# A gated transformer stack on eight cores: the cosine's source for even items, the orders of VectorE, and heads laid out by array quadrant

## The chip, the cores and the metric

One Trainium2 chip, eight cores in two dies of four. The kernel runs as one program on all eight; two cores share one batch of the input. The time is that of the slowest core, in microseconds of device time. Before the change three runs gave 488.02, 488.18 and 488.2 us; the median is 488.18 us.

## What is computed

Two things are computed from the normalised input and multiplied: a plain attention (called layer 0 here), and a stack of six layers, each with local attention and a gated feed-forward. The change lies in the local attention of the stack:

```python
q, k, v = jnp.split(x @ Wqkv, 3, -1)              # 16 heads of 64
q = l2norm(q) * qs;  k = l2norm(k) * ksc
q = q * cos * scale + rotate_half(q) * sin * scale
k = k * cos * inv + rotate_half(k) * sin * inv
out = local_attention(q, k, v)                     # windows of 32 tokens, each sees itself and the one before
x = out @ Wo + x
x = ffn_layer(shift_tokens(x), ...) + x            # layer norm, W1, a * gelu(gate), W2
```

All data are float32. The norms of q and k are not divided out before the scores: the sum of squares of each head and token is made by TensorE, its inverse root is taken, and the scores are multiplied by it afterwards.

## The kernel before, in words

Activations lie with channels on partitions and tokens along the free axis. Each layer is cut into two **parts** (windows `layer` to 7, then 8 to 13) and each part into two **items** of eight heads, so 24 items: an even item is the first half of the heads of a part, an odd item the second. Each engine runs a hand-written order (`ORDER`, line 60) of steps, four strings for the item number modulo 4; `in_order` (line 251) walks it. A step in slot i may belong to item i+1, so the rotation of an **even** item is done in the second and the fourth string, that of an **odd** item in the first and the third.

Steps of one item, with the names of the order:

- PE: `Qa Qb Ka Kb` project q and k (lines 406 and 416) into the PSUM regions bQ and bK; `Va Vb` (line 426) put the values into bQ, so they must wait until q has been read out of it; `Na Nb` (line 440) make the sums of squares in bK; `S0 S1` (line 453) the scores of the heads of parity p; `O0a` to `O1b` (line 471) the outputs; `Ya Yb` the output projection (line 499); `C A H0 H1 H2 D` layer norm and feed-forward.
- ACT: `q k` scale the projections into SBUF (`project`, line 746, line 753 in the profile), `sq sk` square them (line 761), `E0 E1` exponentials (776), `v` the values (718), `r` the roots (809 and 813).
- DVE: `cq ck` multiply by the cosine (`cosine`, line 974): ck reads SBUF (line 985, TENSOR_TENSOR), cq reads q straight from bQ in PSUM (line 982). `hq hk` swap halves (993), `n` steps of the norms' chain (`norms`, line 995: transpose at 1000, line 1006, three small ops in `polish` at 918, 921 and 924, rows at 1012), `w0 w1` weigh the scores (1023, 1026), `t0 t1` transpose the probabilities (1033), `T0 T1` the outputs (1053), `d` the layer norm's deviations (1082 to 1091), `y z` the residuals, `G0` to `G2` the gated hidden units.
- POOL: `uq uk` multiply by the sine (1259), `jq jk` add both parts (1268), `n0 n1` normalise outputs (1287), `W` the outer product of the norms' inverses (1278). `w0` needs W.
- SP: loads; the next layer's weights are fetched piece by piece behind waits on the present one (`weights`, line 291).

A value matmul uses tiles of 128 rows by 32 columns of the array, four side by side. A score matmul uses 64 rows by 32 columns: two tiles on the upper rows and two on the lower. A sum of squares uses 128 rows by 64 columns, two side by side. Each float32 matmul stands as two records in the profile. Lines of PE's instructions all read L377, the helper `mm`.

```python
def value(i, half):
    pe.wait_ge(q_ev, i + 1); pe.wait_ge(sq_ok[0], i + 1); pe.wait_ge(cos_ok[0], i + 1)
def norms(i, t):
    for p in range(2):
        for pp in range(2):
            o = mm(bK[64 * pp:64 * pp + 64, 0:n], sums_to[2 * t + p], ...)
def cosine(i, t):
    v.wait_ge((sq_ok[0], k_ev)[t], i + 1)
```

Of the kernel before, what the change touches and what calls it, by code (L numbers as in the profile page):

```python
# [15 lines left out]
PAIRS = INNER // 128  # L16
W = 32
# [24 lines left out]
GP = PAIRS // 2  # L42
MAXW = 8
MAXT = MAXW * W
# [23 lines left out]
         "G g0 g1 g2 X Z E0 q sq k sk E1 v r k+ sk+ q+ sq+ E0+"),  # L68
    DVE=("T1 w0 cq w1 y t0 t1 hq hk d d d d n n ck s s T0+ G0+ n n n n",
# [3 lines left out]
    POOL=("n0 n1 uq uk jq jk n0+ W",  # L73
# [13 lines left out]
def gated_stack_kernel(nc, x, wq0, wl0, wk0, wv0, vec0, wog0, qkv, wo, par, w1, w2,  # L87
# [5 lines left out]
    with ctx:  # L93
# [9 lines left out]
        centre = const_sb[:, 128:256]  # L103
        sums_to = [const_sb[:, 515 - c:579 - c] for c in range(4)]
        eps = sb("eps", [128, 1])
# [82 lines left out]
        def sems(name, n=2):  # L188
# [23 lines left out]
            sem(n) for n in ("c_mm", "c_sq", "var_mm", "var_ln", "var_ex", "vr", "xn_ok", "hb_mm", "hb_ok"))  # L212
        ss_ln, ss_ex, mean_ok = (sem(n) for n in ("ss_ln", "ss_ex", "mean_ok"))
        h_mm, g_ok, h_ok, z_mm, z_add = sems("h_mm", HN), sems("g_ok", HN), sems("h_ok", HN), sem("z_mm"), sem("z_add")
# [56 lines left out]
        def _(sp):  # L271
# [8 lines left out]
            def projections(layer):  # L280
                k = layer % 2
                sp.dma_start(slab[:, k], qkv[PAIRS * layer:PAIRS * layer + PAIRS].rearrange("k p a c -> p k a c")).then_inc(ld_qkv[k], 16)

            def rest(layer):
                k = layer % 2
                sp.dma_start(wo_sb[:, k], wo[PAIRS * layer:PAIRS * layer + PAIRS].rearrange("k p c -> p k c")).then_inc(ld_wo[k], 16)
                sp.dma_start(w1_sb[:, k], w1[layer]).then_inc(ld_w[k], 16)
                sp.dma_start(w2_sb[:, k, 0:HT, :], w2[layer, 0:HT * 128].rearrange("(j p) n -> p j n", p=128)).then_inc(ld_w[k], 16)
                sp.dma_start(w2_sb[0:TAIL, k, HT, :], w2[layer, HT * 128:HID]).then_inc(ld_w[k], 16)

            def weights(layer):
# [6 lines left out]
                def projected(a):  # L298
                    half = slice(PAIRS // 2 * a, PAIRS // 2 * a + PAIRS // 2)
                    sp.dma_start(wo_sb[:, k, half], wo[PAIRS * layer:PAIRS * layer + PAIRS].rearrange("k p c -> p k c")[:, half]).then_inc(ld_wo[k], 16)  # L300

# [17 lines left out]
                put_out(first + 2)  # L319
                projected(0)  # L320
                scored(first + 3)
                projected(1)
                if layer >= 2:
# [51 lines left out]
        def _(pe):  # L375
# [30 lines left out]
            def query(i, half):  # L406
                part, g, _, ka, _, e = place(i)
                layer, n = part // 2, (e - ka) * W
                inputs(part, g)
                need(pe, v_ev, i)  # L410
                for k in range(2 * half, 2 * half + 2):
                    o = mm(bQ[:, MAXT * k:MAXT * k + n], slab[:, layer % 2, GP * g + k, 0, :], xa[:, W * ka:W * e])
                if half:
                    o.then_inc(q_mm, 1)

            def key(i, half):
                part, g, _, ka, _, e = place(i)
                n = (e - ka) * W
                inputs(part, g)
                need(pe, ss_tr, i)  # L420
                for k in range(2 * half, 2 * half + 2):
                    o = mm(bK[:, MAXT * k:MAXT * k + n], slab[:, part // 2 % 2, GP * g + k, 1, :], xa[:, W * ka:W * e])
                if half:
                    o.then_inc(k_mm, 1)

            def value(i, half):
                part, g, _, ka, _, e = place(i)
                pe.wait_ge(q_ev, i + 1)
                pe.wait_ge(sq_ok[0], i + 1)
                pe.wait_ge(cos_ok[0], i + 1)  # L430
                for w in halves(ka, e, half):
                    for pp in range(2):
                        for hh in range(2):
                            r = 64 * pp + 32 * hh
                            o = mm(bQ[r:r + 32, 128 * (w - ka):128 * (w - ka) + 128].rearrange("p (k c) -> p k c", k=2),
                                   xa[:, W * w:W * w + W], slab[:, part // 2 % 2, GP * g + pp:GP * g + GP:2, 2, 64 * hh:64 * hh + 64])
                if half:
                    o.then_inc(v_mm, 1)

            def norms(i, t):  # L440
                part, g, _, ka, _, e = place(i)
                n = (e - ka) * W
                pe.wait_ge(k_ev, i + 1)
                for k in range(2):
                    pe.wait_ge(sq_ok[k], i + 1)
                for p in range(2):
                    for pp in range(2):
                        o = mm(bK[64 * pp:64 * pp + 64, 0:n], sums_to[2 * t + p], (sqq, sqk)[t][:, 2 * p + pp, 0:n],
                               start=t + p == 0, stop=t + p == 2)
                if t:  # L450
                    o.then_inc(ss_mm, 1)

            def scores(i, p):
# [6 lines left out]
                for w in range(qa, e):  # L460
                    n = W if w == ka and part % 2 == 0 else 2 * W
                    c = 64 * (w - qa) + 64
                    for pp in range(2):
                        for hh in range(2):
                            r, q = slice(64 * hh, 64 * hh + 64), 64 * pp + 32 * hh
                            o = mm(bank(4 + p)[q:q + 32, c - n:c], qr[par][r, 2 * p + pp, W * (w - ka):W * (w - ka) + W],
                                   kr[g][r, 2 * p + pp, W * w + W - n:W * w + W],
                                   start=False, stop=True, skip_group_check=True)
                o.then_inc(s_mm, 1)
# [29 lines left out]
            def out_project(part, half):  # L499
                _, qa, e = windows(part)  # L500
                n, layer = (e - qa) * W, part // 2
                if part % 2 == 0:
                    pe.wait_ge(ld_wo[layer % 2], 32 * (layer // 2) + (32 if layer % 2 else 16))
                need(pe, h_ok[2], part)
# [211 lines left out]
        def _(act):  # L716
# [163 lines left out]
        def _(v):  # L880
# [105 lines left out]

# [418 lines left out]
```

## Time and profile before

| what | value |
|---|---|
| median of three runs | 488.18 us |
| the profiled execution's own time | 488.58 us |
| its span (slowest core, core 5) | 486.8 us |
| spans of the eight cores | 480.4 to 486.8 us |
| busy: PE, weight loads, DVE, ACT, POOL | 85%, 66%, 72%, 56%, 52% |
| matmul records | 8903 |

The profile is of one execution on the slowest core. Busy shares are unions of an engine's instructions over the whole span; the idle time in front of an instruction is put down to whichever instruction released it last. PE's records give the starts as measured; matmuls overlap and their ends are modelled. Layer 0 takes the first 90 us or so, the stack the rest.

### The profile page before, as it was taken

To read this page: it belongs to the slowest core of one execution; us is meant where nothing else is said; L and a number is where in the kernel's file an instruction comes from. 1 tells how busy PE (TensorE), PEld (TensorE's weight loads), DVE (VectorE), ACT (ScalarE), POOL (GpSimd) and SP (SyncE) were. 2 spreads that over 40 slices of the span, in tenths; PEclk is the share of its full clock that TensorE was granted. 3 is DMA by queue.
4 is the path that set the end of the run, shared out by engine and by line. 5 is a ranking of instruction groups with operands and counts; after the bars stand their busy time and mean duration, and the time that the engine had idled before them with its cause. 6 is when DMAs were issued, how large, how long until landed. Compare 5 with 4: busy or idle time off the path is not lost.

```text
span 486.8 us, 20948 instructions; the slowest of 8 cores (480.4 to 486.8 us)
## 1 busy us (share of the span) xinstructions
PE 415.1 (85%) x8903; PEld 319.2 (66%) x8903; DVE 352.3 (72%) x870; ACT 272.0 (56%) x824; POOL 254.0 (52%) x183
## 2 busy tenths in 40 slices
PE   2786897887998989998989979889798897889885
PEld 1464322666876868877777768777677776777663
DVE  5549764485896994896878968779776787767843
ACT  3130357636557656657566675566745566475533
POOL 6353001455855854855738657377562766447520
PEclk9978589997999997999999999999999999999999
DMA  6763000011111111111111121111211112000000
GB/s 143 213 122 109 2 1 3 18 36 30 42 42 52 35 36 34 36 40 54 51 35 36 36 75 51 36 35 36 73 53 34 36 36 76 17 3 3 3 4 12
DMA packets 20268, 21.74 MB, mean 45 GB/s; under 512 B 2033, under 2 KB 18720, under 8 KB 20128
## 3 DMA queue, kind: packets, MB, share of 16 engines
q1 hardware_dynamic: 19960, 19.74, 14.6%
q8 instruction: 71, 1.16, 1.0%
q10 hardware_dynamic: 216, 0.66, 0.7%
q14 instruction: 21, 0.17, 0.1%
HBM read 18.67 MB, written 0.52 MB: 39 GB/s over the span
## 4 chain that ended last, share of the span: by engine, by line
PE 38%; DVE 26%; issue 14%; ACT 11%; POOL 7%; DMA 1%; ACTq 1%; SPq 0%; DVEq 0%; POOLq 0%
PE PS L377 38%; ACT temps L776 7%; POOL weights L1278 4%; DVE temps L993 3%; DVE qr L982 2%; POOL kr L1268 2%; DVE mx L1211 2%; ACT temps L761 2%; DVE root_t L918 2%; DVE temps L1033 2%; DVE temps L1023 2%; DVE kr L985 1%; DVE low L1026 1%; POOL qr L1268 1%; DVE ss_t L1000 1%
## 5 line engine op out<-in xcount | busy, mean ns | idle before, releaser
L1259 POOL TENSOR_TENSOR temps<-temps,rot_sb 128x768 f32<-128x768 f32 (+5 forms) x48 | 83.3, 1754 | 65.3 <-ACT temps L753 65.3
L776 ACT ACTIVATE temps<-temps,low 128x64 f32<-128x64 f32 x256 | 85.8, 340 | 39.9 <-DVE low L1026 39.8
L377 PE MATMUL PS<-xa,slab 128*128 128x192 f32 (+5 forms) x384 | 75.3, 348 | 6.2 <-DVE xa L1060 3.1
L377 PE MATMUL PS<-V,temps 32*32 32x64 f32 x4064 | 70.9, 216 | 5.8 <-DVE temps L1033 3.6
L377 PEld LDWEIGHTS PS<-V,temps 32*32 32x32 f32 x4064 | 60.0, 105 | 20.9 <-issue 11.5
L753 ACT ACTIVATE temps<-PS,par_all 128x768 f32<-128x768 f32 (+5 forms) x48 | 42.0, 874 | 56.4 <-PE PS L377 53.7
L377 PEld LDWEIGHTS PS<-xa,slab 128*128 128x128 f32 x384 | 64.5, 202 | 12.0 <-issue 8.6
L1268 POOL TENSOR_TENSOR kr<-kr,temps 128x768 f32<-128x768 f32 (+5 forms) x24 | 41.8, 1743 | 43.1 <-DVE kr L985 35.9
L1268 POOL TENSOR_TENSOR qr<-qr,temps 128x768 f32<-128x768 f32 (+5 forms) x24 | 42.9, 1788 | 26.9 <-DVE temps L993 26.8
L377 PE MATMUL PS<-slab,xa 128*32 128x128 f32 x1104 | 36.8, 283 | 16.7 <-DVE qr L982 16.7
L776 ACT ACTIVATION_READ_ACCUMULATOR temps<-temps,low 128x1 f32 x256 | 49.0, 191 | 0.0
L1278 POOL TENSOR_TENSOR weights<-rk_row,rn 128x768 f32<-128x768 f32 (+4 forms) x24 | 31.9, 1331 | 30.6 <-DVE rk_row L1012 30.6
L993 DVE STREAM_SHUFFLE temps<-temps 128x768 f32<-128x768 f32 (+5 forms) x48 | 46.9, 1001 | 0.0
L1287 POOL TENSOR_TENSOR oT<-oT,rd_row 128x384 f32<-128x384 f32 (+4 forms) x48 | 43.1, 908 | 5.8 <-DVE rd_row L1045 5.5
L982 DVE SCALAR_TENSOR_TENSOR qr<-PS,par_all,rot_sb 128x768 f32<-128x768 f32 (+5 forms) x24 | 23.5, 980 | 29.8 <-ACT temps L761 29.8
L377 PEld LDWEIGHTS PS<-slab,xa 128*32 128x32 f32 x1104 | 30.5, 113 | 20.8 <-issue 20.5
L377 PE MATMUL PS<-kr,qr 64*32 64x64 f32 (+1 forms) x2048 | 40.2, 225 | 0.7 <-POOL kr L1268 0.7
L377 PE MATMUL PS<-temps,const_sb 128*64 128x192 f32 (+5 forms) x384 | 38.8, 336 | 0.0
L761 ACT ACTIVATE temps<-PS 128x768 f32<-128x768 f32 (+5 forms) x48 | 37.4, 779 | 1.8 <-issue 1.8
L377 PEld LDWEIGHTS PS<-kr,qr 64*32 64x32 f32 x2048 | 32.3, 111 | 8.6 <-issue 6.8
L1023 DVE TENSOR_TENSOR temps<-PS,weights 128x384 f32<-128x384 f32 (+4 forms) x48 | 24.4, 509 | 18.3 <-POOL weights L1278 10.5
L377 PE MATMUL PS<-xc,w_sb 128*128 128x192 f32 (+9 forms) x144 | 29.6, 329 | 9.3 <-DVE xc L1091 7.0
(124 smaller groups left out, 701.3 us busy)
## 6 DMA issues: line engine op xcount, KB each, us to landing
slab<-qkv SPq DMA_DIRECT2D x40, 192.0 KB, 2.4
wo_sb<-wo SPq DMA_DIRECT2D x10, 256.0 KB, 2.9
w_sb<-w SPq DMA_DIRECT2D x6, 341.0 KB
slab<-qkv SPq DMA_DIRECT2D x1, 1536.0 KB, 11.6
rot_sb<-rot SPq DMA_DIRECT2D x1, 896.0 KB, 13.3
w_sb<-w SPq DMA_DIRECT2D x6, 128.0 KB
kst<-kst SPq DMA_DIRECT2D x2, 288.0 KB
wo_sb<-wo SPq DMA_DIRECT2D x1, 512.0 KB, 4.1
```

The source lines that it names most:

```text
L377: return pe.matmul(o, l, r, start=start, stop=stop, **k)
L753: act.activation((qE, kE)[t][:, :, 0:n], src[:, :, 0:n], ACT.Identity, scale=scale(part // 2, t)).then_inc((q_ev, k_ev)[t], 1)
L761: act.activation((sqq, sqk)[t][:, :, 0:n], src[:, :, 0:n], ACT.Square).then_inc(sq_ok[t], 1)
L776: n = act.activation(seg, seg, ACT.Exp, bias=low[:, par, p, w:w + 1], scale=-1.0, accum_out=psums[:, par, p, w:w + 1])
L918: v.tensor_tensor(t, a, r, ALU.mult).then_inc(s, 1)
L982: v.scalar_tensor_tensor(qr[par][:, :, 0:n], bQ.rearrange("p (k t) -> p k t", k=GP)[:, :, 0:n], scale, turn_by, ALU.mult, ALU.mult).then_i ...
L993: v.stream_shuffle(a, a, SWAP).then_inc(sh_ok[t], 1)
L1023: v.tensor_tensor(mine, bank(4 + p)[:, 0:64 * nq].rearrange("p (w c) -> p w c", c=64), weights[:, p, 0:nq, :], ALU.mult).then_inc(x_ok, 1)
L1259: pool.tensor_tensor((uq, uk)[t][:, :, 0:n], (qE, kE)[t][:, :, 0:n], rot_sb[:, 2 * t + 1:2 * t + 2, W * ka:W * e].broadcast_to([128, GP, n ...
L1268: pool.tensor_tensor(r, r, (uq, uk)[t][:, :, 0:n], ALU.add).then_inc(r_ok[t], 1)
L1278: pool.tensor_tensor(weights[:, :, 0:nq, :], rows, rn[:, par, 0:2, qa - ka:e - ka].unsqueeze(3).broadcast_to([128, 2, nq, 2 * W]), ALU.mul ...
L1287: pool.tensor_tensor(a, a, rd_row[:, par, p, 0:nq].rearrange("p w c -> p (w c)").unsqueeze(1).broadcast_to([128, 2, W * nq]), ALU.mult).th ...
```

## The change

1. For even items the cosine of q is taken from the scaled copy in SBUF (as k's is), it waits for that copy alone, and the values no longer wait for the cosine; odd items keep the read from PSUM. ACT's scaling of q now waits for the cosine of the item before.
2. DVE's order: hk moves behind the deviations and two norm steps in the first and third string; G2 moves ahead of T1 in the second and fourth.
3. Item g of a part now takes the head pairs 2k+g, one in each quadrant k of the array's columns. The four score matmuls of a window all use the same half of the rows. The sums of squares use 128 by 32 tiles, four side by side, with a 36-column selector copied once by DVE.
4. The weights of the output projection are loaded quadrant by quadrant: eight DMAs per layer in place of two (one for layer 0).

```diff
-    DVE=("T1 w0 cq w1 y t0 t1 hq hk d d d d n n ck s s T0+ G0+ n n n n",
-         "G1 T1 G2 w0 z w1 cq t0 u hq n n hk ck t1 T0+ n n n n s s",
+    DVE=("T1 w0 cq w1 y t0 t1 hq d d d d n n hk ck s s T0+ G0+ n n n n",
+         "G1 G2 T1 w0 z w1 cq t0 u hq n n hk ck t1 T0+ n n n n s s",
...
-        sums_to = [const_sb[:, 515 - c:579 - c] for c in range(4)]
+        select = sb("select", [128, 36])
+        sums_to = [select[:, 2 - 2 * t:34 - 2 * t] for t in range(2)]
...
+            def projected(layer, quadrants):
+                for q in quadrants:
+                    for h in range(2):
+                        sp.dma_start(wo_sb[32 * q:32 * q + 32, layer % 2, h:PAIRS:2],
+                                     wo[PAIRS * layer + 2 * q + h].rearrange("(m p) c -> p m c", p=32)).then_inc(ld_wo[layer % 2], 16)
...
-                projected(0)
+                projected(layer, range(0, 2))
                 scored(first + 3)
-                projected(1)
+                projected(layer, range(2, 4))
...
-                    o = mm(bQ[...], slab[:, layer % 2, GP * g + k, 0, :], xa[:, W * ka:W * e])
+                    o = mm(bQ[...], slab[:, layer % 2, 2 * k + g, 0, :], xa[:, W * ka:W * e])
...
                 pe.wait_ge(sq_ok[0], i + 1)
-                pe.wait_ge(cos_ok[0], i + 1)
+                if i % 2:
+                    pe.wait_ge(cos_ok[0], i + 1)
...
-                for p in range(2):
-                    for pp in range(2):
-                        o = mm(bK[64 * pp:64 * pp + 64, 0:n], sums_to[2 * t + p], (sqq, sqk)[t][:, 2 * p + pp, 0:n],
-                               start=t + p == 0, stop=t + p == 2)
+                for k in range(GP):
+                    o = mm(bK[32 * k:32 * k + 32, 0:n], sums_to[t], (sqq, sqk)[t][:, k, 0:n], start=t == 0, stop=t == 1)
...
-                            r, q = slice(64 * hh, 64 * hh + 64), 64 * pp + 32 * hh
+                    for k in range(GP):
+                        r, q = slice(64 * p, 64 * p + 64), 32 * k
...
-                if t:
-                    need(act, cos_ok[t], i)
+                need(act, cos_ok[t], i)
...
+            v.tensor_copy(select[:, 0:3], const_sb[:, 513:516]).then_inc(sel_ok, 1)
+            v.tensor_copy(select[:, 3:36], const_sb[:, 547:580]).then_inc(sel_ok, 1)
...
-                v.wait_ge((sq_ok[0], k_ev)[t], i + 1)
+                v.wait_ge(k_ev if t else sq_ok[0] if i % 2 else q_ev, i + 1)
...
-                if t == 0:
+                if t == 0 and i % 2:
...
-                    v.tensor_tensor(kr[g][:, :, W * ka:W * e], kE[:, :, 0:n], turn_by, ALU.mult).then_inc(cos_ok[t], 1)
+                    dst = kr[g][:, :, W * ka:W * e] if t else qr[par][:, :, 0:n]
+                    v.tensor_tensor(dst, (qE, kE)[t][:, :, 0:n], turn_by, ALU.mult).then_inc(cos_ok[t], 1)
```

## Rows read from the trace of the kernel before

**Rows 1.** Spans and mean granted clock of two cores.
```profile
core 2: 480.4 us, clock 0.975
core 5: 486.8 us, clock 0.961
```

**Rows 2.** The page's chain that ended last, by engine.
```profile
PE 38%; DVE 26%; issue 14%; ACT 11%; POOL 7%; DMA 1%; ACTq 1%; SPq 0%; DVEq 0%; POOLq 0%
```

**Rows 3.** Line 982 (the cosine of q): who waited for it, us and times.
```profile
  PE PS L377: 16.7, 13
```

**Rows 4.** The chain in order of time, item 14: start us, us, what.
```profile
321.73 0.39 DVE ss_t L1000
...
323.18 0.93 DVE kr L985
...
324.80 1.25 DVE root_t L918
...
327.23 1.48 POOL weights L1278
```

**Rows 5.** PE in order of time, item 14: start us, us, engine, line, out<-in, tile.
```profile
318.71 1.52 PE L377 MATMUL PS<-slab,xa 128*32 128x128 f32 x48 [1.05 <-DVE qr L982]
320.16 1.52 PE L377 MATMUL PS<-temps,const_sb 128*64 128x192 f32 x16
```

**Rows 6.** ACT in order of time, item 14: sq and sk.
```profile
316.71 0.80 ACT L761 ACTIVATE temps<-PS 128x768 f32<-128x768 f32 x1
...
318.18 0.82 ACT L761 ACTIVATE temps<-PS 128x768 f32<-128x768 f32 x1
```

**Rows 7.** POOL in order of time, item 14.
```profile
316.89 3.61 POOL L1259 TENSOR_TENSOR temps<-temps,rot_sb 128x768 f32<-128x768 f32 x2 [5.09 <-ACT temps L753]
320.46 1.80 POOL L1268 TENSOR_TENSOR qr<-qr,temps 128x768 f32<-128x768 f32 x1
322.23 0.72 POOL L1287 TENSOR_TENSOR oT<-oT,rd_row 128x256 f32<-128x256 f32 x1
324.19 1.81 POOL L1268 TENSOR_TENSOR kr<-kr,temps 128x768 f32<-128x768 f32 x1 [1.23 <-DVE kr L985]
```

**Rows 8.** DVE and POOL in order of time, item 0.
```profile
27.92 1.94 DVE L985 TENSOR_TENSOR kr<-temps,rot_sb 128x1024 f32<-128x1024 f32 x1
...
26.41 2.37 POOL L1259 TENSOR_TENSOR temps<-temps,rot_sb 128x1024 f32<-128x1024 f32 x1 [1.45 <-ACT temps L753]
28.73 3.35 POOL L1268 TENSOR_TENSOR qr<-qr,temps 128x1024 f32<-128x1024 f32 x1
```

**Rows 9.** PE in order of time, item 16.
```profile
351.37 1.42 PE L377 MATMUL PS<-V,temps 32*32 32x64 f32 x84
...
353.68 1.16 PE L377 MATMUL PS<-xa,slab 128*128 128x128 f32 x8
```

**Rows 10.** PE and SP in order of time, item 0.
```profile
26.90 3.64 PE L377 MATMUL PS<-slab,xa 128*32 128x128 f32 x64 [2.13 <-DVE qr L982]
30.47 3.07 PE L377 MATMUL PS<-temps,const_sb 128*64 128x256 f32 x16
...
36.16 0.38 PE L377 MATMUL PS<-kst,slab 96*128 96x512 bf16 x1
...
34.68 0.36 SPq L355 DMA_DIRECT2D wog_sb<-wog  x1
35.09 0.42 SPq L286 DMA_DIRECT2D wo_sb<-wo  x1
```

**Rows 11.** Weight loads in a short window of item 14: eight value loads, six bias loads.
```profile
318.68 0.19 PEld L377 LDWEIGHTS PS<-slab,xa 128*32 128x32 f32 x8 [1.10 <-issue]
...
316.85 0.73 PEld L377 LDWEIGHTS PS<-par_all,w_sb 128*128 128x128 f32 x6
```

**Rows 12.** The page's group of score matmuls.
```profile
L377 PE MATMUL PS<-kr,qr 64*32 64x64 f32 (+1 forms) x2048 | 40.2, 225 | 0.7 <-POOL kr L1268 0.7
```

**Rows 13.** Core 5 from 182 to 189 us: busy us of PE, loads, DVE, ACT, POOL; then clock.
```profile
182.00:189.00 7.00, 7.00 (x71) 6.43 (x70) 3.27 (x7) 2.75 (x13) 0.00 (x0) 0.57 0.09 28
```

More of the change, by code:

```diff
@@ L212, in gated_stack_kernel @@
             sem(n) for n in ("c_mm", "c_sq", "var_mm", "var_ln", "var_ex", "vr", "xn_ok", "hb_mm", "hb_ok"))
-        ss_ln, ss_ex, mean_ok = (sem(n) for n in ("ss_ln", "ss_ex", "mean_ok"))
+        ss_ln, ss_ex, mean_ok, sel_ok = (sem(n) for n in ("ss_ln", "ss_ex", "mean_ok", "sel_ok"))
         h_mm, g_ok, h_ok, z_mm, z_add = sems("h_mm", HN), sems("g_ok", HN), sems("h_ok", HN), sem("z_mm"), sem("z_add")
@@ L282, in projections @@
                 sp.dma_start(slab[:, k], qkv[PAIRS * layer:PAIRS * layer + PAIRS].rearrange("k p a c -> p k a c")).then_inc(ld_qkv[k], 16)
+            def projected(layer, quadrants):
[3 more added lines that the diff above has]
+                                     wo[PAIRS * layer + 2 * q + h].rearrange("(m p) c -> p m c", p=32)).then_inc(ld_wo[layer % 2], 16)
             def rest(layer):
                 k = layer % 2
-                sp.dma_start(wo_sb[:, k], wo[PAIRS * layer:PAIRS * layer + PAIRS].rearrange("k p c -> p k c")).then_inc(ld_wo[k], 16)
+                projected(layer, range(4))
                 sp.dma_start(w1_sb[:, k], w1[layer]).then_inc(ld_w[k], 16)
@@ L411, in query @@
                 for k in range(2 * half, 2 * half + 2):
-                    o = mm(bQ[:, MAXT * k:MAXT * k + n], slab[:, layer % 2, GP * g + k, 0, :], xa[:, W * ka:W * e])
+                    o = mm(bQ[:, MAXT * k:MAXT * k + n], slab[:, layer % 2, 2 * k + g, 0, :], xa[:, W * ka:W * e])
                 if half:
@@ L421, in key @@
                 for k in range(2 * half, 2 * half + 2):
-                    o = mm(bK[:, MAXT * k:MAXT * k + n], slab[:, part // 2 % 2, GP * g + k, 1, :], xa[:, W * ka:W * e])
+                    o = mm(bK[:, MAXT * k:MAXT * k + n], slab[:, part // 2 % 2, 2 * k + g, 1, :], xa[:, W * ka:W * e])
                 if half:
@@ L429, in value @@
                 pe.wait_ge(sq_ok[0], i + 1)
-                pe.wait_ge(cos_ok[0], i + 1)
+                if i % 2:
+                    pe.wait_ge(cos_ok[0], i + 1)
                 for w in halves(ka, e, half):
-                    for pp in range(2):
[L433 to L436, printed above, removed]
+                    for k in range(GP):
+                        o = mm(bQ[32 * k:32 * k + 32, 128 * (w - ka):128 * (w - ka) + 128], xa[:, W * w:W * w + W],
+                               slab[:, part // 2 % 2, 2 * k + g, 2, :])
                 if half:
@@ L443, in norms @@
                 pe.wait_ge(k_ev, i + 1)
+                if i == 0:
+                    pe.wait_ge(sel_ok, 2)
                 for k in range(2):
                     pe.wait_ge(sq_ok[k], i + 1)
-                for p in range(2):
-                    for pp in range(2):
-                        o = mm(bK[64 * pp:64 * pp + 64, 0:n], sums_to[2 * t + p], (sqq, sqk)[t][:, 2 * p + pp, 0:n],
-                               start=t + p == 0, stop=t + p == 2)
+                for k in range(GP):
+                    o = mm(bK[32 * k:32 * k + 32, 0:n], sums_to[t], (sqq, sqk)[t][:, k, 0:n], start=t == 0, stop=t == 1)
                 if t:
@@ L462, in scores @@
                     c = 64 * (w - qa) + 64
-                    for pp in range(2):
-                        for hh in range(2):
-                            r, q = slice(64 * hh, 64 * hh + 64), 64 * pp + 32 * hh
-                            o = mm(bank(4 + p)[q:q + 32, c - n:c], qr[par][r, 2 * p + pp, W * (w - ka):W * (w - ka) + W],
-                                   kr[g][r, 2 * p + pp, W * w + W - n:W * w + W],
-                                   start=False, stop=True, skip_group_check=True)
+                    for k in range(GP):
+                        r, q = slice(64 * p, 64 * p + 64), 32 * k
+                        o = mm(bank(4 + p)[q:q + 32, c - n:c], qr[par][r, k, W * (w - ka):W * (w - ka) + W],
+                               kr[g][r, k, W * w + W - n:W * w + W], start=False, stop=True, skip_group_check=True)
                 o.then_inc(s_mm, 1)
@@ L502, in out_project @@
                 if part % 2 == 0:
-                    pe.wait_ge(ld_wo[layer % 2], 32 * (layer // 2) + (32 if layer % 2 else 16))
+                    pe.wait_ge(ld_wo[layer % 2], 128 * (layer // 2) + 128)
                 need(pe, h_ok[2], part)
```

3 lines of the change are left out of this document (removed), and 4 rows, old and new, of the table DVE.

## The prediction

> **What bounds the kernel now.** The cores come first [rows 1]: all run the same work, the slowest and the fastest lie 6.4 us apart, and the slowest has the lower mean clock. So part of the time belongs to the core and not to the code. The page's chain comes next [rows 2]: PE holds 38% of it, DVE 26%, ACT 11%, POOL 7%, and 14% is issue time. PE is busy 85% of the span, so shorter work on PE pays only in the stretches where PE itself leads. The waits on the cosine of q follow [rows 3]: PE stood 16.7 us behind it, in 13 waits. These are the even items, and they are the pool that part 1 draws on. Last comes one even item of the second string, item 14, engine by engine. PE starts the values at 318.71, released by the cosine, and the sums of squares at 320.16 [rows 5]; DVE transposes the sums at 321.73, makes ck at 323.18, starts the root step at 324.80; POOL's W runs at 327.23 [rows 4]. w0, which the next scores, outputs and feed-forward hang on, needs W. The reader is to see what W hangs on. POOL's jk ends at 324.19 + 1.81 = 326.00 [rows 7]. The root step reads two operands from SBUF, and it lasts 1.25 us in rows 4 although it is a small one: it ends at 326.05, when jk does. So in this item W follows POOL's chain uq, uk, jq, n1, jk and not PE's chain of values and sums. The other even items of this string have the same form; I take 2, 6, 10, 14, 18 and 22 as six of a kind.
>
> **Part 1 in the second string: item 14 replayed.** The scaled q is there just ahead of 316.89, when POOL's sines start on it [rows 7]. The values no longer wait for the cosine; they still wait for sq, which ends at 316.71 + 0.80 = 317.51 [rows 6], so they start near 317.7, 1.0 sooner. The new cosine is a TENSOR_TENSOR on two SBUF operands of 128x768, as kr of L985 is: 0.93 us [rows 4]. It becomes ready at the same moment as POOL's first sine. What two such operations do to each other shows in item 0 [rows 8]: DVE's kr began at 27.92 while a sine ran to 28.78, and lasted 1.94; POOL's join began at 28.73 and lasted 3.35 where a sine of the same size lasts 2.37. They take turns: the one that comes second stands until the first is done. DVE was ready first in item 14 by a few hundredths, so I let cq run 316.84 to 317.8 and the sine follow: uq ends at 319.5 (a little of its start is hidden behind the wait), uk at 321.3, jq at 323.05 (before: 322.26 [rows 7]). ck has its swapped neighbour done by then, waits for jq's end as the second comer, and runs 323.05 to 324.0. n1, which ran at 322.23 beside DVE's other work [rows 7], now follows ck, to 324.5, then jk, to 326.25. That is 0.25 later than before, and W with it: 327.45. If nothing of uq's start is hidden, jk is 0.7 later. In the other direction, were there no taking turns, POOL would keep its times and ck could start as soon as its input is swapped; the norms then let W come at most 1.2 sooner. I take +0.23, near the replay: six items, **+1.4** (bounds −1.2 to +0.7 each).
>
> **Part 1 in the fourth string.** Items 4, 8 and 12 have no n1 between jq and jk. ck then goes straight in at jq's end and jk behind it, and the earlier sums put the swap of k out of the way: 0.25 sooner each, **−0.75**. Items 16 and 20 differ: there w0 follows PE and not W. In item 16 the outputs start at 351.37 and the next projection at 353.68 [rows 9]; values 1.0 sooner and sums half as long bring the outputs forward by 1.1, but the second half is held by DVE's transposes, so 0.95 each: **−1.9**.
>
> **Part 3 on the sums.** Before, 128x64 tiles run two side by side, and 16 records take 1.52 us at 192 columns [rows 5]. Four side by side make 4 sets out of 8. The values show that 128x32 tiles run four abreast: 48 records in 1.52 us [rows 5] (each matmul is two records) is 12 sets of four at 0.127, less than one set of two takes on the sums, 1.52 / 8 = 0.19. Half the sets of 1.52 is 0.76; with a tail the sums take about 0.8, a saving of 0.7 us per item of that size, some 16 us of PE over 24 items. Nearly all of it is covered: in even items by POOL's chain above; in odd items DVE stays back to back from the swap of q to the norm steps, so a sum that is ready sooner waits for DVE. I give −0.2 to item 13, where DVE had a gap, and nothing to the rest. If that cover goes, the saving is on the path; that is rival C.
>
> **Part 3 on the scores.** The four tiles of a window now all stand on the same half of the rows, on four column groups. 2048 records take 40.2 us [rows 12], that is 512 sets at 0.08. The nearest row on the new form is the values': four tiles on one row group, with eight of their loads inside 0.19 us, where six loads of 128 columns one after the other take 0.73 [rows 11]. Eight loads of 32 columns are 256 columns; one after the other at the rate of the latter they would be about 0.24, so they do go partly abreast. I take the scores at no change (bounds: 0 and, from rows 11, 0.05 us a set, 512 sets, 24 us of PE). The Trainium skill, "TensorE: Matmul & The Clock Gate", section "Part 3: Packing small matmuls — row/col tiling", states the opposite of the edit's layout: a weight load passes under running matmuls only when its row group is another one. By that rule the two score halves lose the alternation of upper and lower rows that lets loads run ahead, and the scores take the upper bound; by the rows on the values they don't.
>
> **Part 2, the orders.** In odd items hk moves behind the deviations and two norm steps, and ck stays right behind hk. The layer norm's deviations come up to 1 us sooner (hk is about as long as kr, 0.93 [rows 4]), so H0 does too; ck and jk are where they were to within 0.1, since DVE does the same work before ck. But the two norm steps now come ahead of hk, so where the sums are not ready DVE stands in front of hk and jk. I take +0.1 in five items, **+0.5** (bounds −0.5 to +1.0 each). G2 ahead of T1: G2 waits for H2 from PE, T1 for the outputs; whichever comes late holds the other. At 0, hidden behind ACT's exponentials, ±0.3 each if not. ACT's new wait of q's scaling for the cosine of the item before costs nothing: the cosine is over several us before.
>
> **Prologue.** In item 0 the values start at 26.90, after 2.13 us of waiting for the cosine, and the sums take 3.07 [rows 10]. Values 1.5 sooner, sums 1.5 shorter: up to −3.0 at the first tile of layer 0 (36.16). That tile also needs kst, loaded by DMA, and SP waited for copies of it at 34.68 [rows 10], so part of the 3.0 may turn into a wait on that. I take **−2.0** (bounds 0 to −3.0). The two copies of the selector stand in DVE's idle prologue: nothing.
>
> **Part 4.** SP's issue of a wo load takes 0.42 [rows 10]; seven more are 2.9 us of SP in the prologue, six more in every later layer. SP is behind weights only, with tens of us until y needs wo. Behind them in SP's queue are w1 and w2, due later still. Nothing; at worst the 2.9 once.
>
> **Sum.** −2.0 + 1.4 − 0.75 − 1.9 − 0.2 + 0.5 = **−2.95**. The profiled execution took 488.58 us (span 486.8 and 1.8 around it), so 485.6; the median of the runs is 0.4 lower, so **485.2**. This forecast's own range is 483 to 488.
>
> **Rivals.** A, slower: the shared turn-taking at its full price. Place: the even items of the second string. If POOL's first sine loses a whole cosine (nothing of its start hidden) and n1 keeps standing between jq and jk, jk and W are 0.7 later in each of six items, +4.2; items 16 and 20 give −1.9, the prologue −1, the orders +0.5, and 488.2 + 1.8 is **490.0**. It decides from the point where jk in item 14 ends 9.7 us after the scaled q or later (now 9.1, forecast 9.4). For it: the 3.35 of rows 8. Against: in the fourth string nothing of this hurts.
>
> B, slower: the scores' loads queue on one row group. At 0.03 to 0.05 us for each of 512 sets that is 15 to 24 us; half of it would be on the path, where the scores keep PE from what follows: 485.2 + 8 to 12, **494**. Rows 11 speak against it.
>
> C, faster: PE does lead. If W follows the norms and POOL's lateness is taken up elsewhere, part of the wait of rows 3 comes back: with −1.2 in place of +0.23 in six items the sum is −11.55, **476.6**. For it: the size of rows 3 and PE's 38% of the chain; against: the root step ending with jk.
>
> D, the clock. The slowest core ran a stretch at 0.57 of full clock, the lower of the two levels, while PE was busy throughout [rows 13]; 7.00 × 0.57 is 4.0 at the upper, 3.0 less; some of it is not PE's to lead, so I take 2.7. With one more such stretch on the slowest core 487.9, with one fewer **482.5**. Nothing in the rows says which.
>
> **Chances.** Forecast 0.44, A 0.18, B 0.07, C 0.16, D later 0.08 and sooner 0.07. The measurement tells 0.2%, about 1 us, from no change. Faster: C, D sooner, 0.37 of the forecast and half of D later, 0.61. Slower: B, most of A (0.14), and some of the rest, 0.24. The same: 0.15. The range reaches to C's upper half and to a little above A: 477.5 to 491.5, leaving out B and C's lower half.
>
> **What will show it.** Right: no wait of PE on a cosine in even items; a TENSOR_TENSOR into qr beside POOL's first sine, which is stretched by about 0.9; sums at 0.8 us in 128x32 tiles; score sets still at 0.08; ck beginning where jq ends; W of item 14 some 10.6 us after the scaled q (now 10.3); the first tile of layer 0 near 34. Wrong: W coming a microsecond sooner after the scaled q in the second string (C), or sets of scores at 0.11 or more (B), or jk 9.7 or more after it (A).

## The result, and the profile after

The changed kernel took **504.1 us** (median; 502.73 to 507.41 in four runs) against 488.1 us: a ratio of **1.032**, 95% interval 1.029 to 1.035. The forecast was 485.2, its range 477.5 to 491.5. It was slower by 16 us, by none of the rivals in its size. In some executions on these chips a pair of cores or a die reads a granted clock near 0.81 for 100 us and more; the ratios below leave these executions out, which leaves two for e2 and one each for e9 and e10, except that all of e3's and half of e4's contain such a pair, so their other cores are given as well.

The cores come first, as before (span, mean granted clock):

```profile
core 3: 492.9 us, clock 0.924
core 4: 503.5 us, clock 0.919
```

All eight cores read 0.911 to 0.931, where the two of [rows 1], the slowest and the fastest core, read 0.961 and 0.975. Now even the best core has lost clock. The page's slices of the granted clock (tenths, 40 slices of 12.6 us) and its chain by engine:

```profile
PEclk9996599969998989999979999898799887989999
...
PE 35%; DVE 28%; issue 18%; POOL 7%; ACT 7%; DMA 4%; SPq 0%; DVEq 0%; POOLq 0%; ACTq 0%
```

Digits of 7 and 8 stand all along the stack. Against [rows 2], PE's share of the chain falls and issue time grows: PE leads less.

What was replayed came out nearly to the tenth. Item 14 on core 4, POOL and DVE in order of time (start us, us; the item's scaled q is there at 321.24, where ACT's scaling ends):

```profile
321.32 4.38 POOL L1262 TENSOR_TENSOR temps<-temps,rot_sb 128x768 f32<-128x768 f32 x2 [6.29 <-ACT temps L753]
325.67 1.82 POOL L1271 TENSOR_TENSOR qr<-qr,temps 128x768 f32<-128x768 f32 x1
327.44 1.44 POOL L1290 TENSOR_TENSOR oT<-oT,rd_row 128x256 f32<-128x256 f32 x1
328.84 1.81 POOL L1271 TENSOR_TENSOR kr<-kr,temps 128x768 f32<-128x768 f32 x1
331.88 1.48 POOL L1281 TENSOR_TENSOR weights<-rk_row,rn 128x768 f32<-128x768 f32 x1 [1.23 <-DVE rk_row L1015]
```
```profile
321.27 0.96 DVE L988 TENSOR_TENSOR qr<-temps,rot_sb 128x768 f32<-128x768 f32 x1 [3.06 <-ACT temps L753]
...
326.66 1.64 DVE L988 TENSOR_TENSOR kr<-temps,rot_sb 128x768 f32<-128x768 f32 x1
...
328.91 1.78 DVE L918 TENSOR_TENSOR root_t<-root_a,rn 128x24 f32<-128x24 f32 x1
```

The two sines take 4.38 instead of 3.61 [rows 7], the second comer stands. ck is ready at 326.66 and stands until jq ends at 327.49 (1.64 instead of 0.93 [rows 4]). jk ends 9.41 us after the scaled q (forecast 9.4) and W begins 10.64 after it (forecast 10.6). The page's group of scores, and the group of the sums of squares from the view of lines:

```profile
L381 PE MATMUL PS<-kr,qr 64*32 64x64 f32 (+1 forms) x2048 | 40.9, 227 | 0.5 <-POOL kr L1271 0.5
```
```profile
L381 PE MATMUL PS<-temps,select 128*32 128x192 f32 (+5 forms) x384 | 22.2, 327 | 1.7 <-DMA kst<-oT 0.9 <-ACT temps L761 0.7
```

The scores are where they were (40.2 in [rows 12]). By the rule of the Trainium skill that the prediction weighed ("TensorE: Matmul & The Clock Gate", section "Part 3: Packing small matmuls — row/col tiling") they should have grown; the measurement decides, and four tiles on one half of the rows cost nothing here: 48 records take 0.87 us before (core 2, at 179.20) and after (core 4, at 179.41). The sums took 38.8 us before in the like group and take 22.2, the 16 us forecast.

So where did 16 us go? PE in order of time, odd item 5, core 4 (start us, us, [idle before, releaser]):

```profile
174.20 0.89 PE L381 MATMUL PS<-xc,w_sb 128*128 128x192 f32 x4 [0.39 <-DVE xc L1094]
...
178.37 0.85 PE L381 MATMUL PS<-xc,w_sb 128*85 128x192 f32 x4 [0.82 <-DVE hid L1111]
...
181.53 1.22 PE L381 MATMUL PS<-hid,w_sb 128*128 128x192 f32 x6 [1.24 <-DVE hid L1111]
...
184.78 5.47 PE L381 MATMUL PS<-xa,slab 128*128 128x192 f32 x16
```

and the windows of the same core (after the window: busy us of PE, loads, DVE, ACT, POOL; then granted clock):

```profile
180.00:184.00 4.00, 2.76 (x79) 2.14 (x68) 3.35 (x9) 1.37 (x4) 1.48 (x1) 0.99 0.00 0
184.00:188.00 4.00, 4.00 (x16) 4.00 (x16) 1.87 (x5) 1.98 (x12) 0.00 (x0) 0.50 0.18 53
```

The same stretch of the kernel before, on core 2:

```profile
171.04 0.89 PE L377 MATMUL PS<-xc,w_sb 128*128 128x192 f32 x4 [0.28 <-DVE xc L1091]
...
177.79 1.21 PE L377 MATMUL PS<-hid,w_sb 128*128 128x192 f32 x6 [1.53 <-DVE hid L1108]
...
180.62 2.85 PE L377 MATMUL PS<-xa,slab 128*128 128x192 f32 x16
```

In the layer norm and feed-forward of an odd item PE waits for DVE and ACT several times: here 0.39, 0.82 and 1.24 us, before 0.28 and 1.53. After these waits the clock goes to 0.50, the lower level of 1.2 GHz, and the next projection of 16 records takes 5.47 us where it took 2.85. Here 2.6 us are lost in one group. Before, [rows 13] shows the same fall at the same place, but only on four of eight cores. Core 5, which fell, had waited no longer than core 2, which did not:

```profile
181.46 1.22 PE L377 MATMUL PS<-hid,w_sb 128*128 128x192 f32 x6 [1.53 <-DVE hid L1108]
```

### The profile page after: what moved, and what is told of

Same layout as the page of the kernel before. It is cut to its first block, busy times and chain, and to the rows that moved or that the text cites. A ratio compares the mean times of both kernels' runs of the same rounds, so it can differ in the third digit from the quotient of the medians.

```text
span 503.5 us, 20988 instructions; the slowest of 8 cores (492.9 to 503.5 us)
## 1 busy us (share of the span) xinstructions
PE 419.1 (83%) x8903; PEld 322.5 (64%) x8903; DVE 368.6 (73%) x872; ACT 271.8 (54%) x824; POOL 265.8 (53%) x183
## 3 DMA queue, kind: packets, MB, share of 16 engines
q1 hardware_dynamic: 20552, 19.74, 14.6%
## 4 chain that ended last, share of the span: by engine, by line
PE 35%; DVE 28%; issue 18%; POOL 7%; ACT 7%; DMA 4%; SPq 0%; DVEq 0%; POOLq 0%; ACTq 0%
PE PS L381 34%; DVE kr L988 4%; ACT temps L776 3%; DVE temps L996 3%; POOL temps L1262 3%; DVE root_t L918 2%; DVE mx L1214 2%; POOL kr L1271 2%; DVE ss_t L1003 2%; DMA kst<-oT 2%; POOL weights L1281 1%; DVE root_a L1009 1%; DVE temps L1036 1%; DVE oT L1056 1%; DVE rk_row L1015 1%
## 5 line engine op out<-in xcount | busy, mean ns | idle before, releaser
L1262 POOL TENSOR_TENSOR temps<-temps,rot_sb 128x768 f32<-128x768 f32 (+5 forms) x48 | 92.4, 1947 | 67.6 <-ACT temps L753 67.5
L381 PE MATMUL PS<-V,temps 32*32 32x64 f32 x4064 | 72.8, 219 | 22.4 <-DVE temps L1036 15.2
L381 PE MATMUL PS<-xa,slab 128*128 128x192 f32 (+5 forms) x384 | 86.4, 386 | 5.9 <-DVE xa L1063 3.5
L381 PEld LDWEIGHTS PS<-V,temps 32*32 32x32 f32 x4064 | 61.7, 107 | 39.0 <-DVE temps L1036 18.4
L381 PEld LDWEIGHTS PS<-xa,slab 128*128 128x128 f32 x384 | 74.8, 233 | 11.9 <-issue 8.4
L1290 POOL TENSOR_TENSOR oT<-oT,rd_row 128x384 f32<-128x384 f32 (+4 forms) x48 | 46.1, 972 | 10.5 <-DVE rd_row L1048 5.4
L1281 POOL TENSOR_TENSOR weights<-rk_row,rn 128x768 f32<-128x768 f32 (+4 forms) x24 | 32.0, 1332 | 31.5 <-DVE rk_row L1015 31.5
L381 PE MATMUL PS<-xc,w_sb 128*128 128x192 f32 (+9 forms) x144 | 30.8, 339 | 14.0 <-DVE hid L1111 7.0
L381 PE MATMUL PS<-oT,wo_sb 128*128 128x192 f32 (+4 forms) x192 | 35.5, 337 | 0.2 <-issue 0.2
L381 PEld LDWEIGHTS PS<-xc,w_sb 128*128 128x128 f32 (+1 forms) x144 | 21.3, 183 | 18.7 <-issue 16.0
```

Source lines behind the costliest of these rows:

```text
L381: return pe.matmul(o, l, r, start=start, stop=stop, **k)
L1262: pool.tensor_tensor((uq, uk)[t][:, :, 0:n], (qE, kE)[t][:, :, 0:n], rot_sb[:, 2 * t + 1:2 * t + 2, W * ka:W * e].broadcast_to([128, GP, n ...
L1281: pool.tensor_tensor(weights[:, :, 0:nq, :], rows, rn[:, par, 0:2, qa - ka:e - ka].unsqueeze(3).broadcast_to([128, 2, nq, 2 * W]), ALU.mul ...
L1290: pool.tensor_tensor(a, a, rd_row[:, par, p, 0:nq].rearrange("p w c -> p (w c)").unsqueeze(1).broadcast_to([128, 2, W * nq]), ALU.mult).th ...
```

## The experiments

Three theories stood at first. Theory 1: hk's place in DVE's order makes W late in odd items. Theory 2: the shorter sums leave PE too little to do and its clock falls. Theory 3: the shared turn-taking of cosine and sine (the prediction's rival A) costs more than shown. Ratios are to the kernel before, run on the same chip, with 95% intervals.

**e1: hk's place alone.**

```diff
-    "T1 w0 cq w1 y t0 t1 hq hk d d d d n n ck s s T0+ G0+ n n n n"
+    "T1 w0 cq w1 y t0 t1 hq d d d d n n hk ck s s T0+ G0+ n n n n"
```

> Kernel before with one edit: in DVE's first and third string hk stands behind the deviations and two norm steps. Theory 1 (the order of hk makes W late in every odd item, and the longer pause of PE there brings the 1.2 GHz stretches): 496 to 504 us, odd items' jk 0.8 to 1.1 us later after the scaled q, granted clock of the slowest core 0.95 or less. Theory 2 (the shorter sums leave PE with less to do and the clock falls): 488 to 492, clock as before (0.96 to 0.975). Theory 3 (the cosine from SBUF and POOL's first sine take turns): 488 to 492.

Measured: **1.0224** (1.0185 to 1.0263); granted clock 0.942 to 0.972. Theory 1 holds, for two thirds of the loss. The delay is smaller than expected of jk: ck, which jk waits for, comes 0.4 to 0.9 us later after hq in the eleven odd items (core 2), not 0.8 to 1.1.

**e2: part 1 alone** (the cosine of even items from SBUF, the values' wait for odd items only).

> Kernel before with part 1 alone: cosine of even items from the scaled copy, values no longer behind it. Theory 3 (taking turns costs more than the earlier values give): 494 to 502. Theories 1 and 2: 486 to 491, jk of the second string's even items 0.2 to 0.7 us later after the scaled q, clock as before.

Measured: **0.9948** (0.9907 to 0.9989). Theory 3 falls: part 1 is a gain of 2.5 us.

**e3: parts 3 and 4 alone** (heads by quadrant, sums four abreast, selector, wo by quadrant; old orders, cosine from PSUM).

> Kernel before with parts 3 and 4 alone: head pairs by quadrant, sums of squares four abreast, selector copies, wo by quadrant; old orders, cosine from PSUM everywhere. Theory 2 (shorter sums, less work on PE, clock falls): 496 to 504, clock below 0.95. Theory 1: 482 to 488, clock as before; the two selector copies of 3.4 us show in the prologue and take back part of what the sums give.

Measured: **1.0169** (1.0135 to 1.0204), and this ratio holds more than the change. In each of the six executions at least one pair of cores reads 0.88 to 0.91; in the profiled one cores 2 and 3 stand at 0.81 from 200 to 300 us:

```profile
core 2: 495.4 us, clock 0.891
core 3: 496.4 us, clock 0.888
```

The six other cores of the three executions behind the ratio read 0.922 to 0.958 and take 489.7 us in the mean, 5.9 us more than the cores of the kernel before on this chip (483.8). Theory 2 holds too, at some 1.012: each of the two edits loses time without the other.

**e4: the changed kernel with DVE's old orders** (parts 1, 3 and 4).

> The changed kernel with all of DVE's old orders (parts 1, 3 and 4 without part 2). Theory 1: 482 to 489, odd items' jk back at its old distance from the scaled q, clock 0.96 or more. Theories 2 and 3: 497 or more, clock below 0.95.

Measured: **1.0092** (1.005 to 1.0135), clock 0.930 to 0.958 in the profiled execution; the two of its four executions without such a pair give some 1.006. Between the two expectations: without part 2 the kernel is still slower than before. PE in odd item 5 of core 1, and the windows after it:

```profile
167.97 0.89 PE L381 MATMUL PS<-xc,w_sb 128*128 128x192 f32 x4 [1.09 <-DVE xc L1094]
...
174.73 1.22 PE L381 MATMUL PS<-hid,w_sb 128*128 128x192 f32 x6 [1.53 <-DVE hid L1111]
...
176.21 1.50 PE L381 MATMUL PS<-kr,qr 64*32 64x64 f32 x48
```
```profile
172.00:176.00 4.00, 2.47 (x57) 1.84 (x56) 3.33 (x9) 1.70 (x2) 1.97 (x2) 1.00 0.20 53
176.00:182.00 6.00, 6.00 (x65) 5.62 (x65) 2.66 (x6) 2.37 (x13) 0.00 (x0) 0.50 0.11 33
```

Here the 0.8 us that the sums of this item no longer take turn up as wait: 1.09 us for the layer norm's result, where the kernel before waits 0.28. DVE and ACT make that result no later: from the centring matmul to xc's first matmul it is 4.71 us here and 4.69 before (timeline of PE, 163.26 to 167.97 and 166.35 to 171.04). PE is only through with its own work sooner. Then the second wait, of 1.53, is as before, and the clock falls behind it.

**e5: G2 ahead of T1 alone.**

> Kernel before with G2 ahead of T1 in the second and fourth string of DVE, nothing else. If hk's place is all of what the new orders cost: 487 to 489.5, clock as before. If G2's place costs too: 491 or more.

Measured: 1.0026 (0.9999 to 1.0052): next to nothing.

**e6: the changed kernel with hk back** (G2 stays ahead of T1).

> The changed kernel with hk back ahead of the deviations; G2 stays ahead of T1. If hk's place is all of what the new orders cost, this is the same as the changed kernel with all old orders: 490.5 to 494.5. If G2's place costs where the sums are short: 496 or more.

Measured: 1.0119 (1.0064 to 1.0175), as e4 within the intervals. Of part 2, hk is what costs.

**e7: the sums made as long as they were**, in the changed kernel with old orders.

```diff
+                for k in [*range(GP)] * (0 if t else 2):
+                    mm(bK[32 * k:32 * k + 32, 0:n], sums_to[t], (sqq, sqk)[t][:, k, 0:n], start=True, stop=True)
                 for k in range(GP):
                     o = mm(bK[32 * k:32 * k + 32, 0:n], sums_to[t], ...)
```

> The changed kernel with DVE's old orders, and the sums of squares made as long on PE as they were: q's four matmuls are done twice more ahead, into the place that the real ones then overwrite. Theory 2 (the time that the shorter sums take off PE is what lets the clock fall): 484 to 488.5, granted clock of most cores 0.965 or more, faster than the same kernel without it. Rival (the scores on one half of the rows, the selector copies or the wo loads cost the time): 492 to 496, clock below 0.955.

Measured: **1.0213** (1.0164 to 1.0263), slower than e4 and not faster. The expectation of theory 2 failed in this form: the matmuls stand ahead of the real sums and of everything behind them, so they delay k's sums and the layer norm as well, and the clock still falls in item 5, on all eight cores. This run does not tell the theories apart; the useless work has to stand in the pauses themselves.

**e8: hk behind the deviations but ahead of the norm steps**, on the kernel before.

```diff
+    "T1 w0 cq w1 y t0 t1 hq d d d d hk n n ck s s T0+ G0+ n n n n"
```

> Kernel before with hk behind the four deviations but ahead of the two norm steps. If hk is late because a small norm step that reads SBUF stands ahead of it and waits for POOL's jq to end: ck comes within 0.15 us of its old place, odd items' w0 to w0 within 0.2 of before, 487 to 491. If any later place of hk makes ck and W late: w0 to w0 0.3 to 0.6 longer in every odd item, 495 or more.

Measured: **1.0249** (1.0199 to 1.03). My reason for hk's lateness, the norm step that stands behind jq, is not the main one. What is, shows in DVE's rows of item 9 (core 0), with hq, the first deviation and hk:

```profile
234.35 1.04 DVE L993 STREAM_SHUFFLE temps<-temps 128x768 f32<-128x768 f32 x1
236.54 0.37 DVE L1082 SCALAR_TENSOR_TENSOR PS<-PS,rstd 128x192 f32<-128x192 f32 x1 [1.15 <-ACT rstd L800]
...
237.82 1.00 DVE L993 STREAM_SHUFFLE temps<-temps 128x768 f32<-128x768 f32 x1
...
239.21 0.95 DVE L985 TENSOR_TENSOR kr<-temps,rot_sb 128x768 f32<-128x768 f32 x1
```

and of the kernel before (core 2):

```profile
233.78 1.01 DVE L993 STREAM_SHUFFLE temps<-temps 128x768 f32<-128x768 f32 x1
...
234.71 1.04 DVE L993 STREAM_SHUFFLE temps<-temps 128x768 f32<-128x768 f32 x1
235.97 0.37 DVE L1082 SCALAR_TENSOR_TENSOR PS<-PS,rstd 128x192 f32<-128x192 f32 x1 [0.22 <-ACT rstd L800]
...
237.74 0.95 DVE L985 TENSOR_TENSOR kr<-temps,rot_sb 128x768 f32<-128x768 f32 x1
```

The deviations wait for ACT's rstd. With hk ahead, hk runs in that wait and 0.22 us are left of it; with hk behind, DVE stands 1.15 us and hk, ck and jk stand behind it. From hq to ck it is 3.96 us before and 4.86 in e8. Over the span, DVE's wait for rstd in the view of waits (us in all, times, longest), of before, of e1 and of the changed kernel:

```profile
DVE PS L1082 <- ACT rstd L800: 3.6, 5, 2.1
```
```profile
DVE PS L1082 <- ACT rstd L800: 9.2, 9, 2.1
```
```profile
DVE PS L1085 <- ACT rstd L800: 8.5, 10, 2.1
```

Nothing but hk's place differs between the first two, and the wait grows by 5.6 us (in e13 against e12, below, by 5.6 to 5.8 on each of the eight cores). The norm step adds to it in the changed kernel: in item 11 on core 5 root_a, 24 elements wide, lasts 0.44 us instead of 0.18, because it stands until jq is done, and hk stands behind it too:

```profile
277.53 0.44 DVE L1009 TENSOR_SCALAR root_a<-ss_t 128x24 f32<-128x24 f32 x1
277.90 0.01 DVE L996 LOAD_MASK_SELECT temps<-temps  x1
277.90 1.01 DVE L996 STREAM_SHUFFLE temps<-temps 128x768 f32<-128x768 f32 x1
```

**e9 to e12: useless matmuls in PE's pauses**, on the changed kernel, on e4, on e2 and on the kernel before. They multiply constants into a bank that holds nothing then. How many stand in each pause was chosen per part from the rows, so the fills are not the same in all runs: none to three ahead of D, one ahead of H0 in e9, e10, e13 and e14 and none there in e11 and e12, and four ahead of the scores of item 1 (not among the lines below).

```diff
+                else:
+                    for _ in range(more):
+                        mm(bank(3)[:, 0:256], centre, const_sb[:, 0:256])
...
-                keep_busy(part, 3 if j == 0 else 0)
+                keep_busy(part, 3 if j == 0 else 0, FILL_H[part] if j == 0 else 0)
...
-                keep_busy(part, 1)
+                keep_busy(part, 1, FILL_D[part])
```

> The changed kernel with useless matmuls (identity by constants, into a bank that nobody reads then) put into PE's pauses: one ahead of H0, one to three ahead of D by part, four ahead of the scores of item 1. No engine but PE has more to do. If the pauses of PE let its clock fall and this is most of what the change cost beyond hk's own delay: few stretches at 1.2 GHz left in the stack, granted clock of the cores 0.955 or more, 488 to 496 us. Rival (the waits cost the time by themselves and the clock only goes along): 501 or more.

Measured: 488.54 us, all cores 482.7 to 486.7 (one execution). In the profiled execution the cores 4 to 7 read

```profile
core 4: 486.7 us, clock 0.968
core 5: 487.9 us, clock 0.956
core 6: 485.9 us, clock 0.961
core 7: 483.1 us, clock 0.966
```

where the changed kernel's cores 4 to 7 take 498.2 to 503.5. More work on PE, no other change, and some 15 us are back. The cores 0 to 3 of this execution read 0.901 to 0.908 and are left aside.

> The changed kernel with DVE's old orders (parts 1, 3 and 4) and the useless matmuls in PE's pauses. Clock theory: 480 to 486.5, granted clock 0.965 or more on most cores, so the shorter sums cost nothing once the pauses are filled. Rival (parts 3 and 4 cost by something else): 490 or more.

Measured: 485.45 us, cores 477.1 to 483.7 (one execution), beside 487.95 for the kernel before on that chip; without an interval. The clock, 0.950 to 0.972, is lower than expected. e14 gives an interval for the heads.

> The kernel before with part 1 and the useless matmuls ahead of D and of the scores of item 1. Clock theory: 480 to 485, no stretch at 1.2 GHz in the stack. If sums of half the length are worth something once the clock holds, the kernel with parts 1, 3 and 4 is faster than this one by 1 us or more; if POOL's chain covers them, within 1 us of it.

Measured: 0.9941 (0.9908 to 0.9974). Part 1 alone had 0.9948: little was left for the fill to save. e10, with the short sums, is within 1 us of it (485.45 against 484.58), as expected if POOL's chain covers them.

> The kernel before with the useless matmuls alone. Clock theory: 482 to 486.5 (the stretch near 108 us goes on all cores, that near 180 on the four that had it). If the fills delay what waits behind them: 489 or more.

Measured: 0.9982 (0.9958 to 1.0007). The fill by itself is worth some 0.2% to the kernel before, whose clock rarely falls, and may be worth nothing. At 487.3 us it lies above the expected 482 to 486.5.

**e13 and e14: the fill of e9 on hk's place alone (e1), and that of e10 on parts 3 and 4 alone (e3).**

> The kernel before with hk behind the deviations and two norm steps, and the useless matmuls in PE's pauses. Alone that order measured 1.022 of before. If about half of it is hk's own delay (0.3 to 0.6 us in eleven odd items) and the rest the clock: 1.004 to 1.013 of before, some 490 to 494 us, with next to no stretch at 1.2 GHz in the odd items' pauses. If all of it is hk's delay: 1.02 again.

Measured: **1.0086** (1.0053 to 1.012).

> The kernel before with parts 3 and 4 and the useless matmuls in PE's pauses. Alone parts 3 and 4 measured 1.017 of before. If the clock in the pauses that the shorter sums leave is all of that: 0.990 to 1.001 of before, 483 to 488.5 us. If the scores' layout, the selector copies or the wo loads cost by themselves: 1.008 or more.

Measured: **0.9909** (0.9879 to 0.994), some 4.4 us. It has the lowest ratio of the fourteen, and is faster than both kernels. Its item 5 on core 2, with the fill as const_sb rows:

```profile
170.03 0.70 PE L381 MATMUL PS<-const_sb 128*128 128x256 f32 x2
171.07 0.92 PE L381 MATMUL PS<-xc,w_sb 128*128 128x192 f32 x4 [0.34 <-DVE xc L1099]
...
176.26 1.56 PE L381 MATMUL PS<-const_sb 128*128 128x256 f32 x6
177.92 1.22 PE L381 MATMUL PS<-hid,w_sb 128*128 128x192 f32 x6
...
180.75 2.85 PE L381 MATMUL PS<-xa,slab 128*128 128x192 f32 x16
```
```profile
178.00:182.00 4.00, 4.00 (x69) 3.51 (x70) 3.38 (x7) 2.10 (x12) 0.24 (x1) 1.00 0.16 38
```

The matmuls of hid start 6.85 us after those of xc (6.75 before), so the fill delays them by 0.1; the clock stays at 1.00, and the projection is back at 2.85. Counted over the odd items' feed-forward in eleven parts on eight cores (88 places; the windows view, from 1.5 to 4.5 us after the start of the hid matmuls; granted clock under 0.78):

```
kernel                              places with the lower clock
before                               4   (all in item 5)
e2  part 1 alone                     1
e1  hk's place alone                14
e3  parts 3 and 4 alone             26   (19 of 66 without cores 2 and 3)
e4  changed kernel, old orders      20
e7  as e4, sums as long as before   21
the changed kernel                  39
e12 before, filled                   0
e13 hk's place, filled               0
e14 parts 3 and 4, filled            2
e10 changed, old orders, filled      1
e9  changed kernel, filled           0   (of 44, cores 4 to 7)
```

## Why the prediction was wrong

Two steps failed: that hk's new place leaves ck and jk where they were (part 2), and that PE time saved under a cover is worth nothing either way (part 3), as the sum gave the falls of the clock behind PE's new waits no term. Here is each part of the change, with its own effect separated from the clock's. The own effect is the filled kernel against the filled kernel before (0.9982); the clock's share is what is left of the unfilled one. The runs stand on four chips and their fills differ, so each figure is good to some 2 us.

- **Part 1** (even items): forecast +1.4, −0.75, −1.9 and about half of the prologue's −2.0; measured −2.5 us alone. Item 14's chain came as forecast (9.41 and 10.64 against 9.4 and 10.6), and rival A, the full price of the turn-taking, did not come. PE's waits on the cosine in even items are gone. The prediction took all 13 waits of [rows 3] for those of even items; one, of 1.48 us, is item 1's, and it stands after the change too. That the sum agrees is in part luck. The other even items show in the time from the hid matmuls of one part to those of the next, which holds one even and one odd item (us against e12; medians of eight cores, one execution of each; at items 16 and 20 the cores of e12 differ by up to 1.1 us):

```
even items          forecast each   e11: part 1                     e10: parts 1, 3 and 4
6, 10, 14, 18, 22   +0.23           +0.26 +0.36 +0.23 +0.07 +0.09   +0.23 +0.37 +0.24 +0.07 +0.24
4, 8, 12            −0.25           −0.22 −0.20 +0.48               −0.12 −0.53 −0.56
16, 20              −0.95           −0.32 −0.54                     −1.02 −1.04
```

  With the short sums beside it the replay holds to 0.3 us in each of ten items. Part 1 alone gains nothing in them (+0.2 in all); what it gains it gains in the prologue, where the first tile of layer 0 begins 0.9 us (e11 against e12) to 2.3 us (e2 against the kernel before) sooner in the mean of the cores.
- **Part 2, the step that ck and jk stay "to within 0.1, since DVE does the same work before ck"**, a term of +0.5: wrong in size and in reason. DVE does the same work, but a wait stood ahead of hk's new place that hk used to fill: the deviations' wait for ACT's rstd. From hq to ck it is 3.57 us before and 4.24 in e1, in the mean of eleven odd items on core 2. The prediction did not look at what the deviations wait for. Own effect (1.0086 − 0.9982) × 488 = 5.1 us, close to the 5.6 by which that wait grows; the clock's share (0.0224 − 0.0104) × 488 = 5.9 us. The part of the text that named norm steps ahead of hk as a danger saw a real but smaller term (0.26 us in item 11). G2's place at 0: right.
- **Part 3, the step "Nearly all of it is covered … and nothing to the rest"**: the cover was real, and that was the harm. PE time that had covers turned into waits of PE (in item 5 of e4 all 0.8 us of it: 1.09 for 0.28), and the clock fell behind them. Own effect (0.9909 − 0.9982) × 488 = −3.6 us, where the forecast was −0.2 and the rest of the prologue; the gain lies in items 8, 12, 16 and 20 (−0.32, −0.37, −0.88 and −0.52 in e14, counted as above), which the forecast had put down to part 1. The clock's share can't be taken from e3's ratio; by the means of the cores it is 5.9 us lost without the fill and 2.8 gained with it, 8.7 us. The sums of item 14 take 0.86 us where 0.8 was forecast, though the comparison behind that set matmuls of 128 columns against 192. Scores at no change: right; rival B did not come.
- **Rival D, the clock**: the right mechanism, seen in [rows 13], but left to luck: "Nothing in the rows says which." It gave 2.7 us to one more stretch on one core, and the sum gave the clock nothing. The trace of the kernel before did say more: in the odd items' feed-forward four of eight cores fell at item 5 and none elsewhere (the table), so this place was at the edge, and a part that made PE wait longer there could tip it. In the changed kernel it was 39 places in 88, on all cores.
- **Prologue**: the first tile of layer 0 begins at 32.74 on core 4 after waiting 1.74 us for kst, against the forecast 34. But the cores begin apart: 33.2 to 36.2 before, where the 36.16 of [rows 10] is the latest, and 31.5 to 34.5 after. In the mean it is 34.5 and 33.0, so 1.5 us sooner where 2.0 were forecast, and seven of eight cores now wait for kst, as the prediction had allowed. **Part 4** at nothing: nothing in the rows speaks against it, but wo's loads were not tried alone.

Own effects add up to −2.5 + 5.1 − 3.6 = −1.0 us. The forecast was −2.95, and the two are near only because part 2's miss of 4.6 us and part 3's of some −2.4 offset each other. e9, the whole change with a fill, stands 1.5 us above the filled kernel before in its one execution. The clock's 5.9 + 8.7 = 14.6 us make the sum 13.6, beside 15.6 to 16 measured; by means over the cores all through it is 0.9 + 14.5 = 15.4, beside 15.0. So the replay of waits was good to about 5 us, and what decided was a term that had been put among the chances. These chances have a slip: the terms named for "faster" add up to 0.64 and not to 0.61.

What stays open: why the clock falls in e7's item 5 on all eight cores, where the wait for xc is back to 0.39 us on core 4. That one stretch falls on some cores and not on others is shown, not explained; in the kernel before cores 2 and 5 wait the same 0.28 and 1.53 us. Beside parts 3 and 4 part 1 gains nothing in the stack once the pauses are filled (from the first hid matmuls to the last 330.4 us in e10 and in e14, sums of the medians); whether it does so in the prologue is not settled.

## What to carry to other kernels

Before making PE's work shorter, find what PE will wait for next. Where another engine sets that moment, the time saved becomes a pause, and the clock can fall behind it and cost more than the work did. Read the granted clock by core and by stretch and mark places where some cores fall and some do not; they are at the edge, and filling the pause there with useless matmuls is cheap to try. Before moving an instruction on an in-order engine, look at which wait it stands in: moved behind that wait, it is late by as much of it as it used to fill, though the engine's work is the same.

## What had not been expected of the hardware

DVE's two copies of the selector, 3 and 33 columns wide, took 3.47 and 3.42 us (DVE on core 4, and POOL beside it):

```profile
8.21 3.47 DVE L947 COPY select<-const_sb 128x3 f32<-128x3 f32 x1
...
8.29 3.42 DVE L948 COPY select<-const_sb 128x33 f32<-128x33 f32 x1
```
```profile
8.15 3.51 POOL L1249 MEMSET kst<- 32x4096 f32 x1 [3.38 <-DVE qr L939]
```

POOL's fill of kst runs from 8.15 to 11.66 and both copies end as it does. So a copy and a small TENSOR_SCALAR with one operand each (root_a above) can stand behind a running POOL instruction as well, and not only operations with two operands. The Trainium skill, "SBUF — State Buffer", section "Who interferes with whom", names copies and tensor_scalar among the operations of VectorE that can take the port pair shared with GpSimd, where the second comer waits in full; these rows agree with it. In the kernel before the next copy had stood there in the same way, behind the fill that ends at 12.15 (core 5):

```profile
9.78 2.62 DVE L948 COPY xa<-xT 64x448 f32<-64x448 f32 x1 [0.99 <-ACT xT L718]
```

After the change this copy follows the selector's and ends at 12.43, 0.77 us after the fill and not 0.25. DVE's later steps take that up: its last cast of the prologue begins 7.36 us after the end of the fill, 7.37 before. So the two copies cost nothing here.
